# Attention and mixture of experts on one core: one PSUM bank pair swapped, the PE order changed, and both layer norms by batch-norm statistics on VectorE

**Trace summary.** One profiled execution on the slowest core, in us unless ns is written; L12 is line 12 of the kernel. 1 busy time (PEld: TensorE's weight loads), 2 busy tenths in 40 slices (PEclk: granted clock), 3 DMA queues, 4 the chain that ended last, 5 costly groups with the idle time before them and its releaser, 6 DMA issues.

```text
span 791.6 us, 20320 instructions
## 1 busy us (share of the span) xinstructions
PE 654.4 (83%) x5361; PEld 397.6 (50%) x5361; DVE 489.5 (62%) x1654; ACT 413.3 (52%) x934; POOL 447.3 (57%) x416
## 2 busy tenths in 40 slices
PE   2888888989879797987405999999999999999992
PEld 0555655556554555555302555555555555555551
DVE  3578675666665556665422677676667766767672
ACT  1776556666564555456211555555555555555551
POOL 1113655555455554452773776767577776666666
PEclk9999786787695869597555999999999999999997
DMA  9300000000000000000121333444334344434332
GB/s 351 162 9 20 25 19 20 19 18 13 19 20 22 20 22 19 16 23 16 31 65 30 44 45 44 46 45 45 45 35 46 44 45 45 46 44 45 45 44 15
DMA packets 84051, 34.20 MB, mean 43 GB/s; under 512 B 80431, under 2 KB 80943, under 8 KB 83503
## 3 DMA queue, kind: packets, MB, share of 16 engines
q0 software_dynamic: 27504, 10.10, 13.2%
q1 hardware_dynamic: 56510, 23.68, 11.7%
HBM read 20.21 MB, written 13.34 MB: 42 GB/s over the span
## 4 chain that ended last, share of the span: by engine, by line
PE 25%; issue 10%; DMA 8%; POOL 4%; SPq 1%; POOLq 1%; DVE 1%; ACT 1%; DVEq 1%; another core or an unknown queue 0%; ACTq 0%
PE bank L551 14%; DMA out<-y_out,token 7%; PE bank L565 7%; POOL out L1127 4%; PE bank L533 2%; PE bank L556 1%; PE bank L552 1%; SPq L339 1%; DVE y_out L1028 1%; PE bank L575 1%; SPq L340 0%; POOLq L1137 0%; ACT gate_h L707 0%; POOLq L97 0%; DMA xin<-expert_rows 0%
## 5 line engine op out<-in xcount | busy, mean ns | idle before, releaser
L1127 POOL DMA_INDIRECT out<-y_out,token x159 | 246.8, 1552 | 122.7 <-DVE y_out L1028 64.7
L551 PE MATMUL bank<-xs,w_sb 64*128 64x384 f32 x510 | 183.1, 501 | 14.5 <-DVE y_out L1028 12.0
L552 PE MATMUL bank<-xs,w_sb 64*128 64x384 f32 x510 | 183.7, 502 | 0.0
L1077 POOL DMA_INDIRECT expert_rows<-rows,slot_u x144 | 143.1, 994 | 53.5 <-issue 38.9
L1046 DVE TENSOR_TENSOR hid<-gate_h,bank 128x384 f32<-128x384 f32 x255 | 139.9, 554 | 38.7 <-ACT gate_h L707 23.3
L707 ACT ACTIVATE gate_h<-bank 128x384 f32<-128x384 f32 x255 | 125.0, 491 | 70.7 <-PE bank L552 57.5
L551 PEld LDWEIGHTS bank<-xs,w_sb 64*128 64x128 f32 x510 | 91.5, 189 | 99.2 <-issue 56.8
L565 PE MATMUL bank<-hid,w_sb 128*64 128x384 f32 x612 | 110.0, 494 | 0.2 <-issue 0.2
L622 ACT ACTIVATE pt<-bank 128x512 f32<-128x512 f32 x72 | 43.0, 597 | 118.8 <-PE bank L406 94.3
L552 PEld LDWEIGHTS bank<-xs,w_sb 64*128 64x128 f32 x510 | 91.5, 189 | 0.0
L858 DVE TENSOR_REDUCE smax<-bank 128x8 f32<-128x512 f32 x72 | 49.1, 682 | 68.0 <-PE bank L391 67.8
(11 more groups left out here) (124 smaller groups left out, 1045.7 us busy)
## 6 DMA issues: line engine op xcount, KB each, us to landing
xin<-expert_rows SPq DMA_DIRECT2D x51, 99.0 KB
xin<-expert_rows SPq DMA_DIRECT2D x51, 96.0 KB
w_sb<-w SPq DMA_DIRECT2D x1, 3072.0 KB, 22.4
out<-y_out,token POOLq DMA_INDIRECT x159
out<-res_all SPq DMA_DIRECT2D x18, 128.0 KB
expert_rows<-rows,slot_u POOLq DMA_INDIRECT x144
x_all<-x_win SPq DMA_DIRECT2D x1, 1664.0 KB, 8.8
res_all<-x_res SPq DMA_DIRECT2D x1, 1664.0 KB, 12.3
```

The costliest lines, as they stand in the source:

```text
L551: pe.matmul(ps_h[c % RING], w13_sb[0:C, e, c, :], xs[0:C, :], start=True, stop=True)
L552: pe.matmul(ps_g[c % RING], w13_sb[C:2 * C, e, c, :], xs[C:2 * C, :], start=True, stop=True).then_inc(s_h, 1)
L1077: pool.indirect_dma_start(rows_dram, bass.IndirectOffsetOnAxis(ap=slot_u[:, spar, i // 2, i % 2:i % 2 + 1], axis=0), rows[:, spar, i // 2, ...
L1127: pool.indirect_dma_start(out, bass.IndirectOffsetOnAxis(ap=token[:, c:c + 1], axis=0), y_out[:, c, :], None, compute_op=ALU.add).then_inc ...
```

**Timings so far.**

| | before |
|---|---|
| median of 3 runs | 795.73 us (793.15 to 806.86) |
| profiled execution, time | 793.44 us |
| profiled execution, span | 791.6 us |
| PE busy | 654.4 us (83%) |
| PE weight loads | 397.6 us (50%) |
| DVE busy | 489.5 us (62%) |
| ACT busy | 413.3 us (52%) |
| POOL busy | 447.3 us (57%) |
| mean granted clock | 0.872 of full speed |

**Computes.**

```python
qkv = LN(x, 1e-6) @ W_qkv + b_qkv              # 64 -> 192; 8 heads of 8
q, k = rope2d(q), rope2d(k)                    # in dilated 8 x 8 windows: 64 tokens each, 144 windows
attn = softmax(q * SCALE @ k.T + mask)         # per window and head, 64 x 64; the mask is -inf between regions
x = x + roll(windows_back(attn @ v)) @ W_proj + b_proj
flat = LN(x, 1e-5)
p = softmax(flat @ router_w.T)                 # 8 experts, the best 2, their gates normalised to sum 1
y = sum over the chosen e of gate_e * (silu(flat @ w1[e].T) * (flat @ w3[e].T)) @ w2[e].T   # hidden 682
out = x + y
```

**Patch.** PSUM banks: `ps_k` moves from bank 6 to bank 7 and `ps_q` from bank 7 to bank 6. PE: q and k are computed right after the second turn of probabilities, before projection and logits; the sum of the rotated k comes before the second weighing of values; the third weighing moves to the next body, behind its first scores. DVE rotates k before it adds the residual. ACT makes `k_bd` before it keeps the third turned tile. Both layer norms: DVE's two reductions, squares (and LN2's centring) are replaced by `bn_stats` and `bn_aggr`, one of each per tile, and the variance gets its epsilon from them; POOL's centring of LN1 goes away; the normalising moves from ACT to DVE, one `tensor_scalar` (subtract mean, times rstd) per tile. POOL takes the root of LN1 ahead of the scatters. The diff, without declarations of tiles and semaphores and without the removed `spare` argument:

```diff
@@ -71,7 +71,7 @@
 MASKED_PER_IMAGE = PER_IMAGE // 3
 MASK_TILE = BATCH * (PER_IMAGE - MASKED_PER_IMAGE) // 2
 
-LAG_SCORE, LAG_MAX, LAG_PT, LAG_PV, LAG_PROJ = 4, 4, 5, 5, 8
+LAG_SCORE, LAG_MAX, LAG_PT, LAG_PV, LAG_PV2, LAG_PROJ = 4, 4, 5, 5, 6, 8
 GT = G * P
 
 FILL_GROUPS = 5
...
@@ -211,8 +205,8 @@
         ps_bias = ps[3][C:C + 1, 0:C]
         ps_pt = ps[4]
         ps_pv = ps[5][:, 0:G * 72]
-        ps_k = ps_v = ps[6]
-        ps_xt = ps_q = ps_sum = ps[7]
+        ps_q = ps_v = ps[6]
+        ps_xt = ps_k = ps_sum = ps[7]
         ps_ot = ps[7][0:C, :]
         ps_cnt = ps[1][:, 0:E]
 
...
@@ -287,6 +281,12 @@
             if isinstance(tg, int):
                 return bass.ds(tg, G)
             return bass.ds(nc.s_assert_within(tg, 0, TILES - G, skip_runtime_bounds_check_because="the loops step through whole groups"), G)
+
+        def tile_of(tg, g):
+
+            if isinstance(tg, int):
+                return bass.ds(tg + g, 1)
+            return bass.ds(nc.s_assert_within(tg + g, g, TILES - G + g, skip_runtime_bounds_check_because="the loops step through whole groups"), 1)
 
         def after(eng, s, t, back, scale=1):
 
...
@@ -425,14 +420,15 @@
                 if isinstance(b, int) and b == G:
                     pe.wait_ge(wr_in, 32)
                     pe.matmul(ps_bias, wqkv_sb[0:C, W_VBIAS:W_VBIAS + 1], wproj_sb[0:C, :], start=True, stop=True).then_inc(s_bias, 1)
-                early = isinstance(b, int) and b < LAG_PROJ
                 if isinstance(b, int) and b == LAG_PROJ:
                     pe.wait_ge(cb_in, 48)
 
                 if ok(att_g):
                     scores(att_g, 0, masked)
+                if ok(b - LAG_PV2):
+                    weigh_values(b - LAG_PV2, 2)
                 if ok(b - LAG_PT):
-                    turn_probs(b - LAG_PT, 3, 0 if early else 0)
+                    turn_probs(b - LAG_PT, 3)
                 if ok(b):
                     after(pe, s1xn, b, -(G - 1))
                     after(pe, s_kbd, b - G, -(G - 1))
...
@@ -477,7 +473,16 @@
                         mm = pe.transpose(ps_xn2t[:, m * P:(m + 1) * P], xn2[:, 2 * m:2 * m + 2, :], ident)
                     mm.then_inc(s_x2t, G)
                 if ok(att_g):
-                    turn_probs(att_g + 1, 1, 0 if early else 0)
+                    turn_probs(att_g + 1, 1)
+                if ok(b):
+                    after(pe, s_xtc, b, -(G - 1))
+                    after(pe, s_otc, out_g, -(G - 1))
+                    after(pe, s_vbd, b - G, -(G - 1))
+                    after(pe, s_x2tc, route, -(G - 1))
+                    after(pe, s_place, send, -(G - 1))
+                    hold(pe)
+                    pe.matmul(ps_q, wqkv_sb[0:C, W_QK:W_QK + P], xt[0:C, :], start=True, stop=True)
+                    pe.matmul(ps_k, wqkv_sb[C:2 * C, W_QK:W_QK + P], xt[C:2 * C, :], start=True, stop=True).then_inc(s_qk, G)
                 if ok(out_g):
                     after(pe, s_otc, out_g, -(G - 1))
                     after(pe, s_sub, att_g + 1, 0)
@@ -493,31 +498,22 @@
                         mm = pe.matmul(ps_log[:, m * 2 * E:(m + 1) * 2 * E], xn2_t[:, m, :], router_sb[:], start=True, stop=True)
                     mm.then_inc(s_log, G)
                 if ok(b):
-                    after(pe, s_xtc, b, -(G - 1))
-                    after(pe, s_otc, out_g, -(G - 1))
-                    after(pe, s_vbd, b - G, -(G - 1))
-                    after(pe, s_x2tc, route, -(G - 1))
-                    after(pe, s_place, send, -(G - 1))
+                    after(pe, s_kst, b, -(G - 1))
                     hold(pe)
-                    pe.matmul(ps_q, wqkv_sb[0:C, W_QK:W_QK + P], xt[0:C, :], start=True, stop=True)
-                    pe.matmul(ps_k, wqkv_sb[C:2 * C, W_QK:W_QK + P], xt[C:2 * C, :], start=True, stop=True).then_inc(s_qk, G)
+                    pe.matmul(ps_sum, sum_twins, k_st[:], start=True, stop=True).then_inc(s_sum, G)
                 if ok(att_g):
                     weigh_values(att_g + 1, 1)
 
                 if ok(att_g):
-                    turn_probs(att_g + 2, 2, 0 if early else 0)
+                    turn_probs(att_g + 2, 2)
                 if ok(b):
-                    after(pe, s_kst, b, -(G - 1))
                     after(pe, s_qst, b, -(G - 1))
                     hold(pe)
-                    pe.matmul(ps_sum, sum_twins, k_st[:], start=True, stop=True).then_inc(s_sum, G)
                     for w in range(2 * G):
                         for half in range(2):
                             own = slice(half * C, (half + 1) * C)
                             mm = pe.matmul(ps_v[own, w * C:(w + 1) * C], xt[own, w * N:(w + 1) * N], wqkv_sb[own, W_V:W_V + C], start=True, stop=True)
                     mm.then_inc(s_v, G)
-                if ok(att_g):
-                    weigh_values(att_g + 2, 2)
             groups(pe, body, by_pairs=False)
 
             pe.wait_ge(s_counted, TILES + G)
@@ -596,25 +592,6 @@
             act.wait_ge(c_in, 16)
             act.wait_ge(init_s, 2)
 
-            def normalize1(tg):
-
-                after(act, s1rstd, tg, -(G - 1))
-                after(act, s1c, tg, -(G - 1))
-                after(act, s_xt, tg, 1)
-                for g in range(G):
-                    mm = act.activation(xn[:, g, :, :], ln1_c[:, g, :].unsqueeze(1).to_broadcast([P, 2, C]), ACT.Copy, scale=ln1_rstd[:, g:g + 1])
-                mm.then_inc(s1xn, G)
-
-            def normalize2(tg):
-
-                after(act, s2rstd, tg, -(G - 1))
-                after(act, s2c, tg, -(G - 1))
-                after(act, s_x2t, tg, 1)
-                after(act, s_rows, tg, 1)
-                for g in range(G):
-                    mm = act.activation(xn2[:, g, :], ln2_c[:, g, :], ACT.Copy, scale=ln2_rstd[:, g:g + 1])
-                mm.then_inc(s2xn, G)
-
             def keep_turned(t, jt):
 
                 after(act, s_pt, t, 0)
...
@@ -646,8 +621,6 @@
                                             v[:, :, h * HD:(h + 1) * HD], ACT.Copy, scale=v_mask[:, h:h + 1])
                     mm.then_inc(s_vbd, G)
                     keep_turned(att_g, 0)
-                if ok(route):
-                    normalize2(route)
                 if ok(att_g):
                     exponent(att_g + 1, 1)
                 if ok(out_g):
@@ -665,7 +638,6 @@
                     act.activation(logits[:].rearrange("p a d -> p (a d)"), ps_log, ACT.Copy).then_inc(s_logc, G)
                 if ok(att_g):
                     exponent(att_g + 2, 2)
-                    keep_turned(att_g + 2, 2)
                 if ok(b):
                     after(act, s_sum, b, -(G - 1))
                     after(act, s_score, b - G, -(G - 1))
@@ -673,9 +645,9 @@
                         mm = act.activation(k_bd[:, k, :], ps_sum, ACT.Copy, scale=head_mask[:, k:k + 1])
                     mm.then_inc(s_kbd, G)
                 if ok(att_g):
+                    keep_turned(att_g + 2, 2)
+                if ok(att_g):
                     exponent(att_g + 3, 3)
-                if ok(b + G):
-                    normalize1(b + G)
                 if ok(route):
                     after(act, s2xn, route, -(G - 1))
                     landed(act, route - 2 * G, 1 - par)
@@ -725,56 +697,66 @@
             dve.memset(zero8[:], 0.0).then_inc(s_tile, 1)
             dve.memset(counted[:], 0.0).then_inc(s_counted, G)
 
-            def ln1_total(tg):
-                after(dve, s1mean, tg, 1)
-                dve.reduce_sum(ln1_sum[:], x_all[:, tiles_of(tg), :], AX).then_inc(s1sum, G)
-
-            def ln1_average(tg):
-                after(dve, s1sum, tg, -(G - 1))
-                after(dve, s1c, tg, 1)
-                dve.tensor_scalar(ln1_mean[:], ln1_sum[:], 1.0 / C, None, ALU.mult).then_inc(s1mean, G)
-
-            def ln1_center_squares(tg):
-                after(dve, s1c, tg, -(G - 1))
-                after(dve, s1var, tg, 1)
-                dve.tensor_tensor(ln1_sq[:], ln1_c[:], ln1_c[:], ALU.mult).then_inc(s1sq, G)
-
-            def ln1_squares(tg):
-                after(dve, s1sq, tg, -(G - 1))
-                dve.reduce_sum(ln1_var[:], ln1_sq[:], AX).then_inc(s1var, G)
+            def ln1_parts_of(tg):
+                after(dve, s1stats, tg, 1)
+                for g in range(G):
+                    mm = dve.bn_stats(ln1_parts[:, g, :], x_all[:, tile_of(tg, g), :].rearrange("p a c -> p (a c)"))
+                mm.then_inc(s1parts, G)
+
+            def ln1_statistics(tg):
+                after(dve, s1parts, tg, -(G - 1))
+                after(dve, s1xn, tg, 1)
+                hold(dve)
+                for g in range(G):
+                    mm = dve.bn_aggr(ln1_stats[:, g, :], ln1_parts[:, g, :])
+                mm.then_inc(s1stats, G)
 
             def ln1_variance(tg):
-                after(dve, s1var, tg, -(G - 1))
+                after(dve, s1stats, tg, -(G - 1))
                 after(dve, s1rstd, tg, 1)
```

(127 more changed lines are left out.)

**After the run.** Slower: a run takes 4.5% more time than it did.

| | after |
|---|---|
| median of 10 runs | 831.77 us (829.56 to 835.0) |
| the kernel before beside it, 10 runs | 797.7 us (791.68 to 806.86) |
| ratio, 95% interval | 1.045 (1.0419 to 1.0481) |
| profiled execution, time | 830.22 us |
| profiled execution, span | 828.4 us |

The kernel became 4.5% slower; 748 us had been forecast. Each ratio in this document is taken over fast runs of both kernels, while a median of the kernel before can hold slow ones.

The account below looks back on a forecast made before the run. DVE with its waits was to bound the attention body near 17.3 us: 20.9 - 17.3 = 3.6 us a body, over some 14 bodies 50 us, less 3 for fill and drain, gives 748 us, 8 in 10 between 726 and 780.

Parts of the forecast that it names:

- scatters counted as POOL's own load: On POOL in the attention stage: eight scatters at 1.00 us and 0.3 between them, 10.4 us, below the body's limit.
- the chain of k: Attention loop: rotation, sum, four copies into k_bd, next scores close the loop; PE idles 2.05 us before its scores.
- The 3.6 us a body: Attention stage: each body shortens from 20.9 to 17.3 us, over some 14 bodies 50 us.
- DVE's load: DVE, attention body: loses about 3.5 us, gains 24 small operations of about 4 us, goes from 12.5 to about 13.2 us.
- the limit near 17.3 us: Attention body: DVE at about 13.2 us, with waits for first scores, projection and q and k, sets the length.
- The strongest way to the other side: DVE's queue: 24 small operations at 300 ns, normalising blocked on POOL's root; body 21.5 us, 804 us; slower by over 2%: 0.06.

**Why the prediction was wrong.**

**The main cause of the loss.** The change puts POOL's root of LN1 ahead of the scatters, where it had stood between the fourth and the fifth. The eight scatters of a body then run in an unbroken row, and the rest of the core pays. With nothing but the root put back between them, the changed kernel took 805.25 us, which is 0.9944 (0.9902 to 0.9985) of the kernel before beside it. On the same chip, with a POOL copy of 0.20 us between the scatters in place of the root, it took 835.05 us, a ratio of 1.0298 (1.0267 to 1.0329), and unchanged on another chip 834.74 us. In the kernel before, moving the root behind all eight scatters, and nothing else, gave 852.04 us, a ratio of 1.0509 (1.0479 to 1.0538). And with the scatters of the changed kernel spread in pairs it took 799.02 us, 0.9856 of the kernel before. It is neither PE's tail (832.93 us when the third weighing of values was put back at its old place) nor the layer norms (802.39 us, ratio 0.9984, when they alone were changed and the root stayed between).

**The step that failed: scatters counted as POOL's own load.** The prediction summed eight scatters at 1.00 us and 0.3 between them to 10.4 us, found that below a body's length, and left them. As POOL's time that was right: the row took 10.1 us. But from about 6 us behind the first scatter, PE started its v matmuls 0.72 or 1.4 us apart; ACT, idle for 5.4 us, took up a tile 6.7 us after PE had turned it; and DVE sat idle for 2.14 us ahead of an instruction whose input was ready. About 1.2 us behind the end of the last scatter all three were quick again (below this is called slow issue). On PE alone that is 40.4 us of idle time ahead of the v matmuls in 230 us, or 4.3 us for each body of 24.3 us; the kernel before had none, and the changed kernel with the root put back 6.4 us. The body went from 21.3 to 24.3 us: twelve of them took 256.2 us before and 291.5 us after, which is 35.4 of the 38.9 us by which the first stage grew (first expert matmul at 465.0 instead of 426.1 us).

**It was there to be read.** In the kernel before, the last body that computes q, k and v has no new group and so no root of LN1. It is the only body with v matmuls whose eight scatters run in a row (from 348.25 us), and the only one in which v matmuls stand singly, with gaps of 0.5 to 1.17 us (355.37 to 358.96 us). The forecast looked at ordinary bodies only. Even in those ACT was late: it copied the third turned tile at 223.97 us, 2.5 us after PE had turned it and with nothing else to do, and the four copies into `k_bd`, second in its queue, began at 224.46 us, 1.1 us after their input was ready (223.35). The forecast read PE's idle 2.05 us ahead of the next scores as the end of the chain of k. For the first 1.5 us that holds, since the copies ended at 226.87 us; the last 0.54 us came after them. But part of that chain was ACT's lateness in the time of the scatters, and not work. That this part shrinks with the scatters out of the way fits the 2.5% that the kernel before gained with its scatters in pairs (789.1 us); no run measured it by itself.

**The 3.6 us a body that the new order was to bring.** The forecast put the start of the chain of k about 3 us earlier and took a body to shorten with it. The first half came true: with the root between the scatters, `k_bd` was made from 3.2 us behind the first scatter on (208.69 us), where the kernel before needed 6.25 us, and the next scores began 6.9 us behind it, before 9.2 us (218.21 to 227.41 us). The second half failed: the scores ran into the slow issue of the second four scatters, the last of them was through 11.0 us behind the first scatter, before 11.2 us, and the first softmax waited 4.05 us in place of 4.03. In the bodies shown, the time gained ahead of the scatters' end was spent waiting for it. The new order alone took 800.03 us, ratio 0.9938 (0.9881 to 0.9996): 0.6%, not the 6% of the forecast. Nor does the gain come back when the scatters are spread: in pairs, on one chip, the changed kernel took 799.02 us and the kernel before 789.1 us. There the early q and k matmuls wait 2.2 us a body for ACT's copy of the router's rows, and that copy itself starts about 2 us late, in the time of a pair. How much of the 10 us is this wait was not tried, and what sets the body's length once the rows are gone stays open.

**DVE's load came out nearly as summed.** The prediction put the new statistics and normalising at about 4 us a body, and all of DVE at 13.2 us. Single instructions took longer than its 154 ns (365 and 308 ns for normalising, 211 ns for `bn_stats`), but four in a row overlap: in the timeline the 24 new ones are 4.0 us a body (normalising 1.11 and 0.98 us, `bn_stats` 0.60 and 0.59, `bn_aggr` 0.32 and 0.37). DVE's busy time in 130 us, 72.4 us, is 13.5 us for a body of 24.3 us. It had room: the norms alone changed nothing (ratio 0.9984, 0.9927 to 1.0041). That DVE with its waits would become the limit near 17.3 us was not worked out in the prediction, and no run came near such a body: the shortest of the changed kernel's, with the scatters in pairs, was 21.7 us on average.

**The strongest way to the other side** was named as small DVE operations of 300 ns and a wait for POOL's root, 804 us. The time went that way and 28 us past it, to 831.77 us, but by another cause: DVE waited 0.3 us or less ahead of each kind of normalising, in 230 us.

**What stays open.** How scatters of POOL reach the other engines' issue was not found. The Trainium skill, "Runtime: NRT & Kernel Launch", section "Instruction fetch mechanics", says that a taken branch out of the fetched pages forces a DMA fetch and stalls the engine; the trace speaks against that here, since the two instruction queues moved 15 and 22 packets in the whole span, before and after alike, and none from 213 to 238 us of the kernel after, around the slow stretch shown above; and the slow issue comes also in the body at 348 us, which is not in a loop. The Trainium skill, "Trainium Architecture — The Big Picture", section "What this means for kernel authors", states that on the engines' side of SBUF only the port pair that DVE and GpSimd share contends; the trace shows PE and ACT slowed in the same microseconds as DVE, so by that rule contention for this port cannot be all of it. Open is also what a sufficient break is: a pause of 0.37 us with a copy in it did nothing, one of 1.27 us with the root in it took the loss back, and so did pairs with pauses of 1.4 us and more; whether the length of the pause or the number of scatters between two pauses decides was not tried. And the kernel before took 798 us beside the result and about 810 us on each of the three chips of the experiments, while the kernel after differed by 3 us (831.77 and 834.74); why was not tried.

**What to carry to other kernels.**

An indirect DMA on POOL is not POOL's cost alone: look in the timeline at what the other engines do while several run in a row, and take gaps named "issue" on PE, idle time of ACT behind work long done, and late DVE instructions in the same microseconds as one event. A shorter chain of dependences is worth nothing where it only reaches such a stretch earlier. Before moving the one instruction that stands between DMA issues, ask what it separates; spreading the same scatters in pairs took 2.5% off the kernel before. And read the odd body of a loop, first, last or drained: it may already run the schedule that the change would make everywhere.

**What the runs showed of the hardware that had not been expected.**

- With eight indirect scatters (128 rows each, 0.96 us and 0.3 between them) in a row, PE, ACT and DVE issued slowly. In the bodies shown PE's v matmuls did so from 5.9 us (kernel after) or 6.6 us (kernel before, body at 348 us) behind the first scatter to about 1.2 us behind the end of the last, and came 0.72 or 1.4 us apart.
- ACT is late earlier, and with four scatters already: in the kernel before it left a turned tile lying from 3.3 to 5.8 us behind the first scatter (221.46 to 223.97 us).
- A POOL root of 1.05 us between four and four took about 30 us off the kernel (805.25 us), a POOL copy of 0.20 us at the same place left it at 835.05 us, on the same chip.
- In the kernel before, the row of eight cost more than in the kernel after: about 41 us (852.04 us against 811.32).
- The granted clock was 0.73 in the 130 us after and 0.76 before. In the body shown it fell from 0.93 (222 to 224 us) to 0.50 (224 to 226 us) within PE's slow stretch and was still 0.50 at 228 to 230 us, so that the matmuls behind the stretch ran at 1.2 GHz.
